# The down projection of a ternary-weight feed-forward layer: seven half-size products per two token tiles in place of eight

**Trace summary.** One profiled execution on the slowest core, in us unless ns is written; L12 is line 12 of the kernel. 1 busy time (PEld: TensorE's weight loads), 2 busy tenths in 40 slices (PEclk: granted clock), 3 DMA queues, 4 the chain that ended last, 5 costly groups with the idle time before them and its releaser, 6 DMA issues.

```text
span 1679.0 us, 27450 instructions; the slowest of 8 cores (1665.0 to 1679.0 us)
## 1 busy us (share of the span) xinstructions
PE 1587.8 (95%) x9414; PEld 723.7 (43%) x9414; DVE 1018.3 (61%) x1519; ACT 596.0 (35%) x744; POOL 260.2 (15%) x412
## 2 busy tenths in 40 slices
PE   3899999998999999997999999989999999999996
PEld 2344444443444444443444444434444444444442
DVE  5756667655567368657585255646688888422222
ACT  5657777886841324412203124432111112000000
POOL 3222222344333112111111010000000000000000
PEclk9999999999999999998999999999999999999998
DMA  9325645527698898995845744482143332587641
GB/s 262 88 75 152 183 134 157 116 68 182 139 224 242 188 295 287 310 205 174 240 146 162 254 138 148 157 183 99 69 126 119 126 114 76 149 177 151 150 126 51
DMA packets 176516, 270.39 MB, mean 161 GB/s; under 512 B 105974, under 2 KB 122358, under 8 KB 174076
## 3 DMA queue, kind: packets, MB, share of 16 engines
q1 hardware_dynamic: 148700, 170.04, 36.6%
q0 software_dynamic: 15584, 54.54, 13.5%
q10 hardware_dynamic: 12096, 44.05, 8.3%
HBM read 203.56 MB, written 66.07 MB: 161 GB/s over the span
## 4 chain that ended last, share of the span: by engine, by line
PE 72%; DVE 10%; DMA 6%; issue 5%; ACT 2%; POOL 2%; SPq 1%; DVEq 0%; POOLq 0%; ACTq 0%
PE p_d L829 13%; PE p_g L814 12%; PE p_u L814 12%; PE p_h L748 8%; PE p_mlp L799 7%; PE p_pj L587 6%; PE p_st L699 4%; PE p_ac L728 4%; PE p_pj L601 2%; DMA c_wst<-wgt 2%; ACT b_pt L1292 2%; DMA c_wst<-wdt 1%; PE p_pj L654 1%; SPq L1468 1%; POOL b_pt L1655 1%
## 5 line engine op out<-in xcount | busy, mean ns | idle before, releaser
L1292 ACT ACTIVATE b_pt<-p_st,a_bneg 128x1024 bf16<-128x1024 f32 (+1 forms) x288 | 294.4, 1066 | 91.8 <-PE p_ac L728 59.5
L814 PE MATMUL p_g<-d_wg,d_xqt 128*128 128x512 fp8e4 x1024 | 243.4, 381 | 7.0 <-DVE d_h L1157 7.0
L814 PE MATMUL p_u<-d_wu,d_xqt 128*128 128x512 fp8e4 x1024 | 241.9, 379 | 0.0
L748 PE MATMUL p_h<-c_xn2t,c_w1b 128*128 128x512 bf16 x1024 | 226.4, 382 | 2.4 <-DVEq L1023 2.4
L799 PE MATMUL p_mlp<-c_w2b,c_h1t 128*128 128x512 bf16 x1024 | 223.6, 379 | 0.0
L1383 ACT ACTIVATE d_sg<-p_g,g_dcg 128x512 f32<-128x512 f32 x128 | 88.0, 688 | 310.6 <-PE p_g L814 291.7
L1299 ACT ACTIVATE c_h1t<-p_h,c_cols 128x512 bf16<-128x512 f32 x128 | 87.9, 687 | 246.4 <-PE p_h L748 241.2
L1157 DVE SCALAR_TENSOR_TENSOR d_h<-p_u,g_dcu,d_sg 128x512 f32<-128x512 f32 x128 | 96.0, 750 | 100.3 <-PE p_u L814 74.7
L814 PEld LDWEIGHTS p_g<-d_wg,d_xqt 128*128 128x128 bf16 x1024 | 100.2, 98 | 129.4 <-issue 10.7
L748 PEld LDWEIGHTS p_h<-c_xn2t,c_w1b 128*128 128x128 bf16 x1024 | 100.8, 99 | 125.4 <-issue 8.7
L814 PEld LDWEIGHTS p_u<-d_wu,d_xqt 128*128 128x128 bf16 x1024 | 100.2, 98 | 121.0 <-issue 0.4
(11 more groups left out here) (147 smaller groups left out, 1623.5 us busy)
## 6 DMA issues: line engine op xcount, KB each, us to landing
a_wst<-wgt SPq DMA_DIRECT2D x32, 512.0 KB, 4.4
c_wst<-wgt SPq DMA_DIRECT2D x32, 512.0 KB, 7.4
c_wmc<-wut ACTq DMA_DIRECT2D x32, 512.0 KB, 7.1
c_wst<-wut SPq DMA_DIRECT2D x32, 512.0 KB, 5.2
c_wst<-wdt ACTq DMA_DIRECT2D x32, 512.0 KB, 3.5
scr_hq<-d_hq SPq DMA_DIRECT2D x16, 1024.0 KB, 3.9
d_wsd<-wdt SPq DMA_DIRECT2D x32, 512.0 KB, 3.5
scr_qk<-a_rope SPq DMA_DIRECT2D x64, 128.0 KB, 2.4
```

The lines of the kernel that those rows point to most:

```text
L748: mm = pe.matmul(p_h[n % 2][:], s_w1b[:, w0:w0 + 128], s_xn2t[:].rearrange("p (q k n) -> p q k n", q=4, k=8)[:, :, k, :], start=(k == 0), ...
L814: mm = pe.matmul(p[n % 2][:], s_xqt[t % 4][:, k * 128:(k + 1) * 128], w8[:, k * INNER + oc * 512:k * INNER + (oc + 1) * 512], start=(k == ...
L1292: a.activation(s_pt[n % 4][:].rearrange("p (s q) -> p s q", s=2)[:, :, lo:512], p_st[n % 2][:].rearrange("p (s q) -> p s q", s=2)[:, :, lo ...
```

**Old kernel.**

| what | us |
|---|---|
| median of three runs | 1689.89 |
| the profiled execution's own time | 1680.61 |
| its span on the slowest core, core 1 | 1679.0 |
| spans of all eight cores | 1665.0 to 1679.0 |
| TensorE busy over the span | 1587.8 (95%) |
| VectorE busy over the span | 1018.3 (61%) |
| 1350 to 1400 us (gate and up, with the weights rounded): TensorE, VectorE, GpSimd busy | 50.00, 44.31, 0.00 |
| 1450 to 1550 us (down): TensorE, VectorE, ScalarE, GpSimd busy | 100.00, 27.93, 0.00, 7.92 |
| 1450 to 1550 us: mean busy share of the 16 DMA engines | 0.86 |
| 1550 to 1650 us: mean busy share of the 16 DMA engines | 0.53 |

**Computes.**

```python
def _weight_quant(w):
    scale = 1.0 / jnp.clip(jnp.mean(jnp.abs(w)), 1e-05)
    wq = jnp.clip(jnp.round(w * scale), -1.0, 1.0) / scale
    return w + jax.lax.stop_gradient(wq - w)
def _act_quant(x):
    scale = 127.0 / jnp.clip(jnp.max(jnp.abs(x), axis=-1, keepdims=True), 1e-05)
    xq = jnp.clip(jnp.round(x * scale), -128.0, 127.0) / scale
    return x + jax.lax.stop_gradient(xq - x)
def _bitlinear(x, w):
    return jnp.einsum('bsi,oi->bso', _act_quant(x), _weight_quant(w))
...
gate = jax.nn.silu(_bitlinear(x, w_gate))       # w_gate, w_up: 4096 x 1024
up = _bitlinear(x, w_up)
return _bitlinear(gate * up, w_down)            # w_down: 1024 x 4096
...
x = _layernorm(x + _L0_attn_ref(x, ...))        # x: 8 x 2048 x 1024
x = _layernorm(x + _L0_ffn_ref(x, ...))
```

**Change tried.** The 16 tiles are taken in pairs. The pair's activations (2 tiles x 2 halves of the 4096 inner columns) and the down weights (2 halves of the inner rows x 2 halves of the output columns) are each read as a 2 x 2 matrix of blocks, and the pair's result is made by seven block products (DOWN) in Winograd's form of Strassen's scheme. On whole numbers this gives the same sums. Each block product is 16 matmuls of 512 columns. Five of the seven need sums or differences of activation blocks, which VectorE makes (d_combine, 128 x 2048 bf16 each); in place of four weight blocks there are seven, six of them formed of others: GpSimd makes five sums for each of 16 chunks beside the gate and up products, three of the seven blocks go to DRAM and come back after the last gate and up product. VectorE puts the seven products together in d_pair, ScalarE copies one product per pair (s_s4) and does the normalization and issues the store, which were VectorE's and GpSimd's.

```diff
+    scr_qb = scr("scr_qb", [128, 16 * 1536], F8)
...
-    s_wd8 = at(R_W2, "d_wd8", [128, 32 * DM], F8)
+    s_qb = row(R_W2, "d_qb", 4, 16 * 512, F8, 8 * KB) + row(R_W1, "d_qbl", 3, 16 * 512, F8, 8 * KB)
+    s_wdt = row(R_D, "d_wdt", 2, 5 * 512, F8, 2560)
     s_hq = row(R_W2 + 32 * KB, "d_hq", 2, INNER, BF16, 8 * KB)
     s_h = row(R_V, "d_h", 2, INNER, F32, 16 * KB)
-    s_x2t = row(R_D, "d_x2t", 2, DM, F32, 4 * KB)
-    s_hr = row(R_W2 + 48 * KB, "d_hra", 2, INNER, BF16, 8 * KB) + row(R_W1, "d_hrb", 2, INNER, BF16, 8 * KB)
+    s_x2t = row(R_D, "d_x2t", 2, DM, F32, 4 * KB) + row(R_D + 30 * KB, "d_x2u", 2, DM, F32, 4 * KB)
+    s_hr = row(R_W2 + 48 * KB, "d_hra", 2, INNER, BF16, 8 * KB) + row(R_W1 + 24 * KB, "d_hrb", 2, INNER, BF16, 8 * KB)
+    s_am = [[at(R_D + 38 * KB, "d_am0", [128, 2048], BF16)] + row(R_W1 + 40 * KB, "d_amr", 4, 2048, BF16, 4 * KB),
+            row(R_V, "d_amv", 5, 2048, BF16, 4 * KB)]
     s_wsd = row(R_D + 22 * KB, "d_wsd", 2, DM, F32, 4 * KB) + [at(R_D + 10 * KB, "d_wsd2", [128, DM])]
-    s_y = row(R_D + 10 * KB, "d_y", 2, DM, F32, 4 * KB)
+    s_y = row(R_D + 10 * KB, "d_y", 2, DM, F32, 4 * KB) + row(R_D + 22 * KB, "d_yu", 2, DM, F32, 4 * KB)
+    s_s4 = row(R_D + 18 * KB, "d_s4", 2, 512, F32, 2 * KB)
...
-    p_d = [None, ps("p_d1", [128, 1024], F32, stD)]
+    p_da = [ps(f"p_da{i}", [128, 512], F32, stD) for i in range(2)]
     p_u = [ps(f"p_u{i}", [128, 512], F32, stD) for i in range(2)]
-    p_d[0] = ps("p_d0", [128, 1024], F32, stD)
+    p_db = [ps(f"p_db{i}", [128, 512], F32, stD) for i in range(2)]
+    p_q = [p_db + p_da, p_g + p_u]
...
+    WD_ORDER = [i // 2 + 16 * (i % 2) for i in range(32)]
+
+
+    MIX = ((0, 0, 1, 1, ALU.add), (1, 0, 1, 1, ALU.add), (0, 0, 0, 1, ALU.add),
+           (1, 0, 0, 0, ALU.subtract), (0, 1, 1, 1, ALU.subtract))
+
+    DOWN = ((0, ("b", 1), 0, True), (1, ("a", 0), 1, True), (2, 0, 2, True), (0, 1, 3, False),
+            (1, 2, 4, False), (2, 3, 5, False), (3, 4, 6, True))
+
+    MIXES = {}
+    for _p, _s, _what in (
+            (0, 0, ((0, 1), ("q", 0))), (0, 1, ((0, 2), ("q", 1))), (0, 2, ((0, 3), ("q", 2))), (0, 3, ((0, 4),)),
+            (0, 4, ((1, 0),)), (0, 5, ((1, 1),)), (1, 0, (("q", 3), (1, 2))), (1, 1, ((1, 3),)), (1, 2, ((1, 4),)),
+            (1, 3, ((2, 0),)), (1, 4, ((2, 1),)), (1, 5, ((2, 2),)), (2, 0, ((2, 3),)), (2, 1, ((2, 4),)),
+            (2, 2, ((3, 0),)), (2, 3, ((3, 1),)), (2, 4, ((3, 2),)), (2, 5, ((3, 3),)), (3, 0, ((3, 4), (4, 0))),
+            (3, 1, ((4, 1),)), (3, 2, ((4, 2),)), (3, 3, ((4, 3),)), (3, 4, ((4, 4),)),
+            *((_p, _s, _w) for _p in (4, 5, 6) for _s, _w in (
+                (0, ((_p + 1, 0), (_p + 1, 1))), (1, ((_p + 1, 2),)), (2, ((_p + 1, 3),)), (3, ((_p + 1, 4),))))):
+        MIXES[_p, _s] = _what
...
-        def d_down(t):
-            pe.wait_ge(hr_ld[t % 4], 16 * (t // 4 + 1))
-            if t == 0:
-                pe.wait_ge(w_done, 3)
-                pe.wait_ge(q_3, NWQ + 32)
-            elif t >= 2:
-                pe.wait_ge(e_y, t - 1)
-            dst, hqt = p_d[t % 2], s_hr[t % 4]
-            for k in range(32):
-                for h2 in range(2):
-                    mm = pe.matmul(dst[:, h2 * 512:(h2 + 1) * 512], hqt[:, k * 128:(k + 1) * 128],
-                                   s_wd8[:, k * DM + h2 * 512:k * DM + (h2 + 1) * 512],
-                                   start=(k == 0), stop=(k == 31), skip_group_check=True)
-            mm.then_inc(d_dn, 1)
+        def d_down(p):
+            bank = p_q[p % 2]
+            for i, (u, left, right, fresh) in enumerate(DOWN):
+                if i == 0:
+                    pe.wait_ge(hr_ld[(2 * p + 1) % 4], 16 * (p // 2 + 1))
+                    if p == 0:
+                        pe.wait_ge(d_mix, 5 * 16)
+                    elif p == 1:
+                        pe.wait_ge(d_h, 128)
+                    else:
+                        pe.wait_ge(e_c, 10 * (p - 1))
+                elif i == 1:
+                    pe.wait_ge(hr_ld[2 * p % 4], 16 * (p // 2 + 1))
+                else:
+                    pe.wait_ge(d_cb, 5 * p + i - 1)
+                if i == 3:
+                    pe.wait_ge(e_u, p + 1)
+                elif i in (4, 5):
+                    pe.wait_ge(e_c, 10 * p + i - 3)
+                if p == 0 and i >= 4:
+                    pe.wait_ge(wp_ld[i - 4], 48)
+                if i < 2:
+                    side, half = left
+                    src = s_hr[(2 * p + (side == "b")) % 4][:, half * 2048:(half + 1) * 2048]
+                else:
+                    src = s_am[p % 2][left][:]
+                for k in range(16):
+                    mm = pe.matmul(bank[u][:], src[:, k * 128:(k + 1) * 128],
+                                   s_qb[right][:, k * 512:(k + 1) * 512], start=(fresh and k == 0),
+                                   stop=(k == 15), skip_group_check=True)
+                mm.then_inc(d_dn, 1)
 
         pe.wait_ge(c_q, 14)
         for t in range(NT):
             for oc in range(8):
                 if t == WD_TERN - 1 and oc == 7:
                     pe.wait_ge(c_q, 16)
-                    w_total(2, p_d[0][:, 0:1])
+                    w_total(2, p_db[0][:, 0:1])
                 d_gate_up(t, oc)
-        for t in range(NT):
-            d_down(t)
+        for p in range(NT // 2):
+            d_down(p)
...
         def d_ternary(i):
-            n = NWQ + i
-            ws, out = s_wsd[n % 3], s_wd8[:, i * DM:(i + 1) * DM]
+            n, ch = NWQ + i, WD_ORDER[i]
+            ws, k = s_wsd[n % 3], ch % 16
+            mix = s_wdt[k % 2]
             v.wait_ge(q_ld[n % 3], 16 * (n // 3 + 1))
-            chained(v.tensor_scalar(out, ws[:], s_whalf[:, 5:6], None, ALU.is_lt, saturate=False))
-            v.scalar_tensor_tensor(out, ws[:], s_whalf[:, 4:5], out, ALU.is_gt,
-                                   ALU.subtract, saturate=False).then_inc(q_3, 1)
+            if ch >= 16:
+                out = mix[:, 512:1536]
+                chained(v.tensor_scalar(out, ws[:], s_whalf[:, 5:6], None, ALU.is_lt, saturate=False))
+                v.scalar_tensor_tensor(out, ws[:], s_whalf[:, 4:5], out, ALU.is_gt,
+                                       ALU.subtract, saturate=False).then_inc(q_3, 1)
+                return
+            if k >= 2:
+                v.wait_ge(q_st[k % 2], NWQ * 4 + 16 * (k // 2))
+            out, part = s_qb[3][:, k * 512:(k + 1) * 512], ws[:, 0:512]
+            chained(v.tensor_scalar(out, part, s_whalf[:, 5:6], None, ALU.is_lt, saturate=False))
+            dv.inc(v.scalar_tensor_tensor(out, part, s_whalf[:, 4:5], out, ALU.is_gt, ALU.subtract,
+                                          saturate=False))
+            out, part = mix[:, 0:512], ws[:, 512:1024]
+            chained(v.tensor_scalar(out, part, s_whalf[:, 5:6], None, ALU.is_lt, saturate=False))
+            v.scalar_tensor_tensor(out, part, s_whalf[:, 4:5], out, ALU.is_gt, ALU.subtract,
+                                   saturate=False).then_inc(q_3, 1)
...
-        def d_y(i):
-            y, t = s_y[i % 2], i
-            v.wait_ge(d_dn, i + 1)
-            v.wait_ge(dx_ld[i % 2], 16 * (i // 2 + 1))
-            if i >= 2:
-                v.wait_ge(o_st[i % 2], 16 * (i // 2))
-            v.scalar_tensor_tensor(y[:], p_d[i % 2][:], s_cbd[:, t:t + 1], s_x2t[i % 2][:],
-                                   ALU.mult, ALU.add).then_inc(e_y, 1)
-            v.wait_ge(e_y, i + 1)
-            dv.inc(v.bn_stats(s_bn[:, 0:6], y[:, 0:512]))
-            chained(v.bn_stats(s_bn[:, 6:12], y[:, 512:1024]))
-            chained(v.bn_aggr(s_mv[:, 0:2], s_bn[:]))
-            v.tensor_scalar(s_mv[:, 1:2], s_mv[:, 1:2], LNEPS, None, ALU.add).then_inc(c_var, 1)
-
-        def d_norm(i):
-            y = s_y[i % 2]
-            v.wait_ge(c_rs, NT + i + 1)
-            v.tensor_scalar(y[:], y[:], s_mv[:, 0:1], s_mv[:, 2:3],
-                            ALU.subtract, ALU.mult).then_inc(e_n, 1)
-            v.wait_ge(e_n, i + 1)
+        def d_combine(p, j):
+            if j == 0:
+                for t in (2 * p, 2 * p + 1):
+                    v.wait_ge(hr_ld[t % 4], 16 * (t // 4 + 1))
+                if p >= 2:
+                    v.wait_ge(d_dn, 7 * (p - 1))
+                elif p == 0:
+                    v.wait_ge(xq_st, 16 * 16)
+                    for i in (2, 3):
+                        v.wait_ge(q_st[i], NWQ * 4)
+            elif p == 0 and j == 1:
+                v.wait_ge(d_u, 8 * NT)
+            t0, h0, t1, h1, op = MIX[j]
+            v.tensor_tensor(s_am[p % 2][j][:], s_hr[(2 * p + t0) % 4][:, h0 * 2048:(h0 + 1) * 2048],
+                            s_hr[(2 * p + t1) % 4][:, h1 * 2048:(h1 + 1) * 2048], op).then_inc(d_cb, 1)
+
+        def d_fill(p, s):
+            for what, j in MIXES.get((p, s), ()):
+                if what == "q":
+                    d_quant(NT - 1, j)
+                else:
+                    d_combine(what, j)
+
+        def e_stat(t, h):
```

(192 more changed lines are left out.)

**Predicted.** The prediction took TensorE to bound the down stage, with VectorE and DMA keeping up: 1689.9 us less 27.6 us of matmuls, plus 6 us (3 first-pair waits, 2 late loads, 1 VectorE slowing), gives 1668 us, range 1657 to 1686.

**After the run.** Change in run time: +0.62%.

The changed kernel took 1705.77 us, the kernel before 1691.11 us beside it on the same chips (medians of 15 runs each). The ratio is 1.0062, 95% interval 1.0041 to 1.0084: slower by 0.6%, about 10.5 us. (Executions in which a die ran at a visibly lower clock are left out of the ratio, which is why it is smaller than the medians suggest.) The prediction was 1668 us.

What follows compares the result with a forecast made beforehand.

Steps and rivals of the forecast that it cites:

- Fewer matmuls: Down stage: 896 matmuls left of 1024, 0.216 us each, 193.4 us in place of 221.03; 27.6 us leave the path.
- VectorE in the down stage: Down stage: five activation sums at 1.3 us, 6.5 us; with evacuations and statistics some 18 of 24.2 us per pair.
- Gate and up stage: Gate and up: VectorE's slack (busy 44.31 of 50 us) takes the split rounding; 1 us for slowing beside GpSimd's 80 sums.
- Waits in the down stage: Down stage: 3 us of waits in the first pair, which also fetches 3 MB of weight sums; 2 us for late loads.
- The strongest way to slower: Down stage: residual and transposed loads don't overlap, 31.4 us per pair, 1705 us; slower by over 0.5% had chance 0.07.
- The tail: After the last matmul: the 15.8 us to the end stay about the same.

**Why the prediction was wrong.**

The forecast was 1668 us, faster by 22 us; the change made the kernel slower by 0.62% (interval 0.41 to 0.84%), about 10.5 us. The matmuls saved are there, but two losses of about the same size ate them.

The main cause, and the one that the runs isolate best, is that GpSimd's 80 weight sums and VectorE's rounding and quantization hold each other up in the gate and up stage, where VectorE is close to the limit: the stage went from 444.0 to 464.6 us, and with the sums left out, and all else of the change kept, it took 442.6 us on every core and the kernel had a ratio of 0.9952 (0.9910 to 0.9994) in place of 1.0062. The second cause is the order of the loads and a store on SyncE's queue: the down stage, 218.3 us, took 204.3 us with two edits to that order alone (the first four residual loads ahead of two transposed loads, the store of the last tile behind two others), and with these and nothing left out the ratio was 0.9958 (0.9937 to 0.9980), so that the change in that order makes the kernel 0.4% faster.

Against the forecast's terms, gate and up missed by 19.6 us (+20.6 where +1 was put), the down stage by 20.1 us (-2.5 where -27.6 and +5 were put), and the tail by 7.9 us the other way.

- **Fewer matmuls: right.** The prediction took 896 matmuls at 0.216 us, 24.2 us per pair. Once the first pairs are through, the changed kernel's pairs follow one another at 24.17 us.
- **VectorE in the down stage: right.** It took 1.3 us for a sum of 2048 columns in bf16 and found room for five per pair; they took 1.22 us, and from the fourth pair on TensorE didn't wait.
- **Gate and up stage: the first step that failed.** The prediction put 1 us on a slowing of VectorE beside GpSimd, with no row behind it, and it was 20.6 us. The slack that it read, 50 less 44.31 us busy in 50, was right, and the split of the rounding fits into it: with GpSimd's sums left out and the split kept, TensorE waited 0.2 us for VectorE in that stage. Beside a sum, though, VectorE's rounding pieces of 512 columns went from 0.48 and 0.75 us to as much as 1.31 and 1.40 us, and the sums from 1.08 to 1.54 us. The pieces of 8 of the 16 split chunks meet a sum, and so does the quantization 8 times; with that VectorE is filled (46.44 of 50 us busy), and a tile takes 30.4 us in place of 27.6. The page "SBUF — State Buffer" of the Trainium skill, section "SBUF: two separate sides", says that VectorE and GpSimd share one pair of ports, locked for a whole instruction, and that operations of VectorE with two SBUF inputs or in a two-port mode need it. The trace agrees on which operations stretch: the rounding step with two inputs in SBUF does, and so do the rounding and quantization steps with a single input there, which take 0.69 to 0.74 us for 1024 columns where the maximum takes 1.22; that they run in a two-port mode is not shown by itself. The product of gate and up (d_h, 0.75 us), which has one operand in an accumulator, and the maximum, which has a single input, keep their durations. In the trace a meeting costs such an operation 0.28 to 0.83 us, less than the 1.08 us of the shortest sum, since the operation starts 0.4 to 0.8 us after the sum. It does look as if one waited for the other: each rounding piece that met a sum ended 0.28 or 0.55 us after it, which is the piece's own 0.48 or 0.75 us less 0.2.
- **Waits in the down stage: the second step that failed, right in place, wrong in cause and size.** The prediction allowed 3 us for the fetched weight sums in the first pair and 2 us for late loads. The changed kernel lost 24.9 us there (218.3 less 193.4 for its matmuls): one wait of 12.3 to 18.4 us, one of 5.3 to 7.8 us, and matmuls at the lower clock behind them. The prediction added up durations of loads and compared them with the time of a pair; it never asked which load stands in front of which. Two transposed loads held SyncE's queue for 21.3 us, and the residual row that VectorE needs 11 us into the stage was queued behind them; in the kernel before it had been fetched earlier. Behind the second wait is the store of the last tile's activations, placed ahead of the next transposed loads, that waits for work which VectorE does only in the second pair. With the residual loads and this store moved, the two waits vanished and the down stage took 204.3 us. The wait that the prediction had named, for the weight sums, came out only then, with 1.6 to 24.4 us by core (24.4 us on a core whose DMA engines moved 146 GB/s at the start of the stage, 1.8 us on one where they moved 244): its 3 us were too few on most cores as well. Why that fetch is slow on some cores is open.
- **The strongest way to slower: did not happen.** It had the residual loads and transposed loads pacing every pair at 31.4 us; the later pairs took 24.17 us. That its total, 1705 us, lies near the measured time is chance.
- **The tail: wrong, to the kernel's good.** The prediction took the time after the last matmul as about unchanged, 15.8 us; counted from the last matmul's start it was 8.3 us on all cores in place of 16.2 us. Before, GpSimd issued the last store at 1669.03 us and the execution ended at 1679.0; now ScalarE's queue issues it at 1695.81 us and the end comes at 1698.8, 3.0 us later in place of 10.0. Both stores land about 3 us after their issue, so that the other 7 us come after the landing. That they belong to GpSimd as the issuer is a guess, which no run tests by itself.

Summed over the stages: +20.6 in gate and up, -2.5 in the down stage, -7.9 in the tail, +10.2 us.

**What to carry to other kernels.**

An engine that looks idle is not free if it shares something with the engine that sets the pace: before work is given to GpSimd beside a VectorE that is 89% busy, ask which of VectorE's operations would meet it, and add a measured delay for each meeting. When loads move, write down the order of each queue and what every entry waits for, not only the bytes: here one load that was needed soon stood behind two that held the queue for 21.3 us, and TensorE lost 12.3 to 18.4 us. And a saving on the pacing engine counts only as far as the engines that feed it have room in the same stretch.

**What the runs showed of the hardware.**

- A transposed load of 1 MB occupied the queue that issued it for 4.6 to 16.2 us, about 7 us in the median of 16; the two of the first pair, while the weight sums were fetched, took 21.30 us together. A plain load of 0.5 MB occupied it for 0.3 to 1.8 us (0.94 us for the first two) although it landed 3.8 to 8.8 us after its issue. The residual rows queued behind those two transposed loads were issued only when both were done, at 1494.77 us.
- After the wait of 12.3 us TensorE ran at the lower clock level for 5 us (a weight load every 0.43 us, from 1502.8 to 1507.9 us; granted clock 0.51 from 1503 to 1508 us), then at the upper one again.
- VectorE's rounding of 128 x 512 fp32 to fp8 took 0.48 us (one input) and 0.75 us (two inputs in SBUF) alone, and 0.95 to 1.31 and 1.40 us when it met a sum of GpSimd's of 128 x 512 fp8; the sum went from 1.08 to 1.54 us. An operation that reads an accumulator, and the maximum, did not stretch.
- The end of the execution came 10.0 us after the issue of a last store by GpSimd, and 3.0 us after one by ScalarE's queue.
